# Spreading the last chunk's step sizes over batches 1 to 4, and the search's counts ahead of the first batch's turned rows

### Which function is being tuned?

```python
# state-space block (D = 256 channels, N = 16 states, K = 4 taps)
X_main = silu(conv1d(Xn @ W_up1.T) + conv_b)
pp = X_main @ W_ll.T + b_ll
delta = softplus(pp[..., :D])               # the step sizes
Bm, Cm = pp[..., D:D+N], pp[..., D+N:]
A = -exp(A_log); dA = delta[..., None] * A
A_bar = exp(dA); B_bar = (A_bar - 1) / dA * (delta[..., None] * Bm)
H_t = A_bar_t * H_{t-1} + X_main_t * B_bar_t      # scan over 256 tokens
Y = einsum(C_t, H_t) * silu(Xn @ W_up2.T)
x1 = x + Xin + Y @ W_down.T + b_down
# expert mixture: which 256 tokens does each expert take
scores = softmax(xt @ Wr)                   # 2048 x 8
G, idx = top_k(scores.T, 256)               # per expert
x1 += scatter_add(G * (gelu(xt[idx] @ W1 + b1) @ W2 + b2))
# layer 1: retention block and a mixture of 16 experts, top 2 (not touched)
```

### Which lines change?

The four pairs of `last_steps` go from steps 8 to 11 of batch 0 to step 11 of batches 1, 2, 3 and 4. ScalarE makes the exponentials and logarithms for them at steps 3 and 7 of batch 1 instead of 1 and 7 of batch 0, and waits for the last pair ahead of batch 6 instead of batch 1. The loads of the first two experts' weights, which use the same buffers, are issued behind the band of batch 5 instead of batch 1. On TensorE the turned rows and projection of batch 0 stand behind the second product group of the last chunk instead of the first (and so behind all 15 counts), `pro2` behind the first half of the last step sizes, and the counts of ties 2 and 3 products earlier. ScalarE's copies for batch 0 follow; a single exponential of one column stands behind them. Two products of the identity, which nobody reads, stand ahead of batch 0 on TensorE.

```diff
-                    if b == 0 and s < 12:
+                    if b == 0 and s < 4:
                         dve.wait_ge(S["dve_link"], link.n)
-                        if s < 4:
-                            add_log(2 + s)
-                        elif s >= 8:
-                            last_steps(s - 8)
-                        dve_at["steps" if s > 3 else "logs"] = link.n
+                        add_log(2 + s)
+                        dve_at["logs"] = link.n
+                    if 0 < b < 5 and s == 11:
+                        dve.wait_ge(S["dve_link"], link.n)
+                        last_steps(b - 1)
+                        dve_at["steps"] = link.n
...
-            c_spread(1)
-            sp.wait_ge(S["dve_link"], dve_at["steps"])
-            for e in range(2):
-                weights(e)
-            for b in range(2, NB):
+            for b in range(1, NB):
                 c_spread(b)
+                if b == 5:
+                    sp.wait_ge(S["dve_link"], dve_at["steps"])
+                    for e in range(2):
+                        weights(e)
...
-                if g == 52:
+                if g == 50:
                     count_ties(0)
                     count_ties(1)
-                if g == 55:
+                if g == 52:
                     count_ties(2)
...
-                    if j == NC - 1 and q == 0:
+                    if j == NC - 1 and q == 1:
                         pe.wait_ge(S["rows_x"], 16)
                         pe.wait_ge(S["sum_ready"], 1)
                         pe.wait_ge(S["sp_free"], 6)
                         pro1a(0)
                         pro1b(0)
-                    if j == NC - 1 and q == 1:
-                        pro2(0)
...
                     m.then_inc(S["sp_ps"], 1)
+                    if j == NC - 1 and h == 0:
+                        pro2(0)
...
             pe.wait_ge(S["dve_link"], dve_at["place"])
+            for _ in range(2):
+                pe.matmul(bank[5][:, :], ident[:, :], ident[:, None, :].broadcast_to([P, 4, P]), start=True, stop=True)
             for b in range(NB):
                 main(b, b % 2, b < NB - 1)
...
-                            act.wait_ge(S["dve_link"], dve_at["steps"])
+                            act.wait_ge(S["dve_link"], dve_at["placed"])
...
-                    if not later(b, 1):
-                        if s == 0:
-                            size_parts(NC - 1)
-                        if s == 1:
+                    if b == 0 and s == 0:
+                        size_parts(NC - 1)
+                    if b == 1:
+                        if s == 3:
                             size_exps(NC - 1)
                         if s == 7:
                             logarithms((6, 7))
...
-                    if j == NC - 1 and q == 0:
+                    if j == NC - 1 and q == 1:
                         pro_a(0, 0)
-                    if j == NC - 1 and q == 1:
-                        pro_b(0)
+                if j == NC - 1:
+                    pro_b(0)
+                    nc.scalar.activation(sm[:, 3, 0:1], colv[:, C_EPS:C_EPS + 1], ACT.Exp)
...
-            main(0, 0, True)
+            for b in range(6):
+                main(b, b % 2, True)
             act.wait_ge(S["dve_link"], dve_at["steps"])
-            for b in range(1, NB):
+            for b in range(6, NB):
                 main(b, b % 2, b < NB - 1)
```

### What does the profiler show before the change?

The page is one execution under the profiler, slowest core; times in us unless marked ns, Lnnn a source line. Parts: engine busy times, 40 slices in busy tenths (PEclk is TensorE's granted clock), DMA queues, the critical chain, the costliest instruction groups (busy, mean ns, idle before and its releaser), DMA issues.

```text
span 561.4 us, 14195 instructions
## 1 busy us (share of the span) xinstructions
PE 501.7 (89%) x4743; PEld 359.5 (64%) x4744; DVE 405.5 (72%) x1007; ACT 326.6 (58%) x794; POOL 366.9 (65%) x333
## 2 busy tenths in 40 slices
PE   2999987869999999999899999896799899999980
PEld 0733445546667676666566776453567899999970
DVE  6456649898989999999982345588676766666664
ACT  2687679757898988987234335056755444444420
POOL 3278685778799999999786777602667145455550
PEclk9999996879999999999999999997999899999995
DMA  7899923070642615527526546797111222222107
GB/s 222 141 181 346 295 90 90 8 289 5 218 137 94 229 20 219 148 100 245 170 58 178 175 151 204 214 369 259 44 47 55 53 52 57 61 60 54 50 10 224
DMA packets 70639, 78.93 MB, mean 141 GB/s; under 512 B 18225, under 2 KB 56232, under 8 KB 67642
## 3 DMA queue, kind: packets, MB, share of 16 engines
q1 hardware_dynamic: 63850, 65.28, 37.4%
q0 software_dynamic: 5392, 11.76, 8.5%
q10 hardware_dynamic: 1344, 1.18, 0.7%
HBM read 56.65 MB, written 22.59 MB: 141 GB/s over the span
## 4 chain that ended last, share of the span: by engine, by line
PE 72%; DVE 14%; DMA 4%; issue 4%; ACT 3%; POOL 1%; SPq 1%; DVEq 0%; POOLq 0%; ACTq 0%
PE banks L1203 10%; PE banks L1213 10%; PE banks L1667 9%; PE banks L1654 8%; PE banks L1430 5%; PE banks L1290 5%; PE banks L1364 3%; DVE arena L571 3%; PE banks L1130 2%; PE banks L1394 2%; PE banks L1450 2%; PE banks L1507 2%; PE banks L1154 1%; DVE hbuf L769 1%; PE banks L1188 1%
## 5 line engine op out<-in xcount | busy, mean ns | idle before, releaser
L2117 POOL TENSOR_TENSOR arena<-arena,bd 128x512 f32<-128x512 f32 x121 | 153.5, 1296 | 26.2 <-DVE arena L571 20.4
L571 DVE TENSOR_TENSOR_SCAN arena<-banks,arena 128x256 f32<-128x256 f32 x256 | 154.9, 668 | 10.0 <-PE banks L1203 9.9
L1791 ACT ACTIVATE arena<-delta,nega 128x256 f32<-128x256 f32 x256 | 109.8, 497 | 29.1 <-PE banks L1213 20.2
L2213 POOL DMA_INDIRECT pair_rows<-w1b,xnT x48 | 50.1, 1044 | 58.3 <-DVE w1b L858 51.2
L1667 PE MATMUL banks<-arena,hbuf 128*128 x384 | 54.7, 285 | 0.7 <-issue 0.2
L1654 PE MATMUL banks<-xsT,xm 128*128 128x128 f32 x384 | 51.1, 276 | 0.8 <-DVE acc L832 0.8
L1667 PEld LDWEIGHTS banks<-arena,hbuf 128*128 128x128 f32 x384 | 46.5, 191 | 3.5 <-issue 2.0
L1654 PEld LDWEIGHTS banks<-xsT,xm 128*128 128x128 f32 x384 | 46.6, 192 | 1.4 <-DVE acc L832 1.0
L1203 PE MATMUL banks<-xnT,xnw 44*128 44x172 f32 x384 | 39.8, 343 | 6.0 <-DVE arena L571 3.4
L2161 POOL DMA_INDIRECT expert_rows<-gate,zbuf x32 | 35.2, 1099 | 14.8 <-issue 8.8
L1879 ACT ACTIVATE hbuf<-banks,colv 128x512 f32<-128x512 f32 x32 | 22.0, 688 | 37.5 <-PE banks L1290 36.8
(11 more groups left out here) (313 smaller groups left out, 989.7 us busy)
## 6 DMA issues: line engine op xcount, KB each, us to landing
bd<-c_rows SPq DMA_DIRECT2D x16, 1024.0 KB, 9.1
expert_rows<-blank SPq DMA_DIRECT2D x8, 1024.0 KB, 9.1
xnT<-expert_rows SPq DMA_DIRECT2D x4, 1024.0 KB, 5.1
bd<-in_w SPq DMA_DIRECT2D x4, 1024.0 KB, 13.9
arena<-in_w SPq DMA_DIRECT2D x4, 1024.0 KB, 14.2
slots_in<-blank POOLq DMA_DIRECT2D x1, 3120.0 KB
xnT<-slots_in SPq DMA_DIRECT2D x48, 65.0 KB
xnw<-expert_rows SPq DMA_DIRECT2D x3, 1024.0 KB
```

Source lines behind the costliest of these rows:

```text
L571: m = V.tensor_tensor_scan(ring[:, s, r, :], dw_view(s)[:, 2 * (s % 2) + r, :], ring[:, s, r, :], 0.0, ALU.add, ALU.mult)
L1791: m = nc.scalar.activation(ring[:, s, r, :], delta[:, half(s), bass.ds(b * L, L)], ACT.Exp, scale=negs[:, half(s), n:n + 1])
L2117: nc.gpsimd.tensor_tensor(ring[:, s, :, :], ring[:, s, :, :], c_view(par, s), ALU.mult).then_inc(S["z_pool"], 1)
L2213: nc.gpsimd.indirect_dma_start(out=yd, out_offset=bass.IndirectOffsetOnAxis(ap=xs[:, u, P:P + 1].bitcast(I32), axis=0), in_=ys[:, u % 4, : ...
```

### What were the times without the change?

| | before |
|---|---|
| median of 3 runs | 564.65 us |
| the profiled execution: time, span | 563.26 us, 561.4 us |
| granted TensorE clock, mean | 0.96 |
| TensorE, busy share of the span | 89% |
| VectorE (DVE) | 72% |
| GpSimd (POOL) | 65% |
| ScalarE (ACT) | 58% |
| chain that ended last: TensorE, VectorE | 72%, 14% |

### Faster or slower?

Run time went up by 0.89%.

| | before | after |
|---|---|---|
| median (19 runs each) | 564.94 us | 567.89 us |
| lowest to highest | 559.0 to 569.03 us | 563.51 to 573.16 us |
| ratio after / before, 95% interval | | 1.0089 [1.0063, 1.0116] |
| the profiled execution: time, span | 563.26, 561.4 us | 572.5, 570.7 us |
| granted TensorE clock, mean | 0.96 | 0.952 |

The kernel became 0.9% slower, about 5 us; the ratio compares the fast runs of the two kernels (the medians over all runs lie 2.95 us apart), and the profiled execution after is a slow one, so its trace is read for what happens in the batches and not for its total.

The account below looks back on a forecast made before the run. VectorE was taken to set batch 0's end, and TensorE to be without idle time in later batches; 11 us less by batch 0's end, less 4 given back, made 7 us off: 557.5 us, range 550.5 to 564.5.

Parts of the forecast that it names:

- That batch 0 gets shorter: Batch 0, its end set by VectorE: moving the pairs out and the turned rows behind the counts makes its end 11 us earlier.
- 8.8 for the pairs: VectorE in batch 0: the four pairs of step-size operations last 8.8 us, and nearly all of it comes off.
- the search's 6 us of waiting: Before the scans the search waits for TensorE, 3.25 us for a count and 2.73 for ties; 4 us were to go.
- less 2: Two extra products, and later bands still needing their round trip through memory, give back about 2 us.
- The slow clock that was feared for batch 0: TensorE's granted clock of 0.76 stays low through a shorter batch 0, where the extra products then cost double.
- That ScalarE's exponentials and logarithms can move to batch 1: ScalarE has room to run ahead in batch 1, so they move there; no cost of their own was counted.
- That a pair costs a later batch about 1 us: Batches 1 to 4: a 2.34 us pair makes VectorE 23.7 us, 0.7 over; TensorE waits 1 us each, 4 us.
- The way to the other side: Pairs stop TensorE for their whole 8.8 us and batch 0's clock stays low: net loss 2 to 3 us, 567 us.

### Why was the prediction wrong?

**The outcome and its cause.** The change was forecast to take off 7 us, to 557.5, and the kernel became 0.9% slower, about 5 us (ratio 1.0089; medians 564.94 and 567.89 us). The main cause is the four pairs of VectorE operations behind step 11 of batches 1 to 4: with them left out (the step sizes of batches 6 and 7 then lack a part), and nothing else changed, the kernel took 552.14 us, a ratio of 0.9831 to the kernel before instead of 1.0089.

**That batch 0 gets shorter: right, and undersized.** Forecast were 11 us by its end: 8.8 for the pairs, 4 of the search's 6 us of waiting, less 2. The end of batch 0 came 14.3 us earlier, at 111.73 us instead of 126.02. The search waited 4.05 us less, and the first scan came 2.0 us earlier, at 87.52 us instead of 89.56: that part is as forecast. The other 12.3 us are batch 0 itself, from 36.5 us down to 24.2, and there the 8.8 were too few. The forecast counted the pairs alone; with them gone TensorE's stops went too, and its mean granted clock from 87 to 118 us was 0.94 instead of 0.76. No run parts the clock's share from the rest. With the pairs moved and TensorE's order left as it was, the end came 8.7 us earlier. That this is so near the 8.8 is luck: batch 0 itself was 10.1 us shorter in that execution, and its first scan 1.5 us later. The slow clock that was feared for batch 0 did not come there.

**That ScalarE's exponentials and logarithms can move to batch 1: right.** Without the pairs, but with these in place, batch 1 took 22.1 us, TensorE busy throughout.

**That a pair costs a later batch about 1 us: the step that failed.** The prediction took a pair at the 2.34 us that it had in batch 0, put it on a busy time of 21.40 in 23.00 us, and passed on 0.7 us and a little. Batches 1 to 5 lost 19.3 us instead of 4 (16.4 in the trace with the pairs moved alone). Three things were missed. The first hangs on GpSimd, which in batch 0 often waited for a scan between the pairs, as in this line of the kernel before:

```profile
111.95 1.63 POOL L2117 TENSOR_TENSOR arena<-arena,bd 128x512 f32<-128x512 f32 x1 [1.81 <-DVE arena L571]
```

- *The pair has no fixed length.* In batch 0 GpSimd had such waits, 1.81 us each, beside three of the four pairs. Behind step 11 of a later batch GpSimd works through a row of multiplications, and there the pairs took 4.01, 2.78, 3.07 and 3.06 us. With the pairs taken apart, one and the same operation took 0.66 us behind step 4, with GpSimd waiting, and 2.81 us behind step 11, where it ended 0.56 us after the last multiplication of the row. That GpSimd is what VectorE waits for is read from how the ends line up; no run took GpSimd's row away. And the row is not all: with the pairs behind step 4, the pair of batch 2 was done at 139.95 us in the middle of nine multiplications that ran from 135.22 to 147.23 us without a gap.

  The page "SBUF — State Buffer" of the Trainium skill, section "Who interferes with whom", states that a VectorE instruction with two inputs in SBUF contends with a GpSimd instruction that reads SBUF, and that the loser blocks for the whole instruction. The traces agree on the contention (0.66 against 2.81 us), but behind step 11 VectorE lost to more than one instruction: it waited out the rest of the row.

- *Idle time is not room where it is needed.* VectorE's 1.6 us of idle time per batch lie at other steps. Stops of 2.8 to 4.0 us behind step 11 became waits of TensorE of 1.42 to 2.66 us, and TensorE had no idle time to make them good. The place counts here too: behind step 4 stops of 2.1 to 3.2 us became waits of at most 0.91 us. In traces at the full clock, one each, the five batches lost 8.2 us with all of the work behind step 11, 7.2 with half of it there, and 4.5 with all of it behind step 4; that last kernel took 559.87 us, 0.9949 of the time before.

- *A wait of TensorE costs more than its length.* Behind the waits of 2.66 and 1.70 us the products of a fill took 2.09 us instead of 1.15, the 1.2 GHz level of the clock instead of 2.4, for 10 and 14 us. With products put into the waits the clock held in the trace and the loss there fell from 19.3 to 8.2 us, so some 11 us of it were the clock; of the total that kernel gave back only 0.8%, so the clock's share in a typical execution stays open.

**The way to the other side** was named with 567 us, near the measured time, but by another course, so that its nearness is luck: it had the pairs cost their 8.8 us in sum and the clock stay low in batch 0. The pairs stopped TensorE as it said; the clock fell in batches 1 and 4, behind the stops themselves.

### What carries over to other kernels?

Before work is moved into a full pipeline, look at the very place: how much of a stop there reaches the engine that has no idle time, and what the engines beside it do just then. An operation's length is to be read where it will stand, not where it stood; here the same operation differed by a factor of four between two steps of one batch. And when TensorE has no idle time, count a stop once as a wait and once more for the clock that may fall behind it.

### What was not expected of the hardware?

A VectorE operation of 0.66 us can take 2.2 to 2.8 us beside GpSimd's row and end only behind its last multiplication: the one of 2.81 us lasted over the rest of one multiplication and the whole of the next, of 1.24 us each. In other batches it got in between two multiplications; these runs do not show what decides. TensorE's clock fell behind waits of 2.66 and 1.70 us and not behind waits of 1.42 and 1.71 us of the same kernel; with the pairs moved alone it fell behind one wait of 1.72 us and not behind another. So the length of the wait alone does not tell.
